# Tridiagonalisation by reflections on eight cores: two scratch columns move to PSUM, one subtraction moves behind the reciprocals

## The chip, the cores and the metric

The kernel runs on the 8 cores of one Trainium2 chip. Every core computes the same eigenproblem and then its own share of the batch, 16 of 128 samples. The time of a run is the device time of the slowest core, in microseconds; lower is better. Engines are called as the profile calls them: PE (matmuls), PEld (its weight loads), DVE (VectorE), ACT (ScalarE), POOL (GpSimd), SP (which only issues transfers here).

## The reference, cut to what matters

From a 120x120 adjacency matrix the reference builds a scaled Laplacian, takes all its eigenvectors `U`, and uses them as the mixing weights of a graph layer with attention over 128 samples of 120x512:

```python
degv = A.sum(axis=0) + A.sum(axis=1) - jnp.diagonal(A)
dinv = jax.lax.stop_gradient(degv ** (-0.5))
Lap = jnp.diag(degv) - A
Ln = dinv[:, None] * Lap * dinv[None, :]
_, U = jnp.linalg.eigh(Ln)
agg = jnp.einsum('vn,bvd->bnd', U, features)
h = jax.nn.relu(agg @ W1 + b1)
out = h @ W2 + b2
...
z = w_y + x
return jnp.einsum('nv,bvd->bnd', U, z) + z
```

Around it stand layer norms, a non-local attention block (softmax, two pooled projections) and a last mixing by `adj * adj`.

## The kernel before, in words

The program is written engine by engine: the order of each engine's instructions is the order in the text, and engines wait for each other through semaphores only. No planner and no cost model has a hand in it. It has four stretches in time: the tridiagonalisation of the scaled Laplacian (118 steps, one after the other); counting sweeps that find the eigenvalues, beside which the first layer norm and the first product of all 16 samples run; the eigenvectors; and then the attention over the 16 samples.

The change lies in the first stretch. Step `k` works on the leading `n = 119 - k` rows; tiles are one column wide there, except `A`, which is `n x n`. Because nearly all operands are single columns, the duration of an instruction is its fixed cost, and the stretch is a long chain of short instructions. One step goes like this:

- PE sums products of the current column over partitions (`dots`, in bank 1) and multiplies `A` by the column (`zcol`, bank 0).
- DVE, in `reflect(k, n)`: reciprocal of the squared length (L437), the sign (L440), ACT takes the square root (L1116), DVE its reciprocal (L450); then `pre`, a pair of half sums, written to `pair_scratch`; `vcol`, for which PE is waiting; `u1_norm` from `root`, `sign` and `pre`; the subtraction `guard` (L460); the reciprocals of the pair (L462); the next reflector `refl[U_HAT:U_AGAIN]` (L465).
- PE multiplies `vcol` by the columns (`proj`, bank 2). DVE then forms `share`, the new diagonal entry `Db`, the next column `refl[COLUMN_A]` (which starts PE's next `dots`), `scale_back` (L475), the gap to the old diagonal (L479, which waits for PE's transpose L1305), `refl[D_COL]` and `refl[GAP_COL]` (L485).
- Beside this a second chain updates `A` by two outer products: POOL `mcol` (L1030, waits for DVE's L485 of the step before), ACT `urow_outer` (L1105), POOL `A1 = A - urow_outer` (L1033), PE's transpose of `mcol` (L1286) and ACT `mrow_outer` (L1109), POOL one column of the new `A` (L1037), POOL the rest (L1039), PE's transposes L1305 and L1307. PE's next `dots` is queued behind these two transposes.

The helper `stt` (L381) issues every `scalar_tensor_tensor`, so six different operations of a step share that line and are told apart by their tiles: `pair_scratch<-reflect_cols,bank` is `pre`; `reflect_cols<-bank,reflect_cols` is `vcol`; `u_norm<-reflect_cols,pair_scratch` is the write of `u1_norm`; `reflect_cols<-reflect_cols,bank` is `share`; `Db<-reflect_cols,bank` is the new diagonal; `refl<-refl,reflect_cols` is the next column. The pair PE `bank<-refl,reflect_cols` x2 is `proj`.

A wait of an engine stands in its own queue, so everything behind it waits too. PSUM bank 5 isn't used in this stretch.

Of the kernel before, what the change touches and what calls it, by code (L numbers as in the profile page):

```python
# [5 lines left out]
def spectral_attention_mix(  # L6
# [17 lines left out]
    ALU = mybir.AluOpType  # L24
# [3 lines left out]
    B, N, D = x.shape  # L28
# [29 lines left out]
    (HALF_SIGN, INV_S, SIGNED_HALF_S, INV_ROOT, ROOT, INV_U1, INV_NORM, V_COL, V_GUARDED, SHARE, GAP, CHANGE) = range(12)  # L58
    GAP_COL, D_COL, U_BESIDE, U_HAT, U_AGAIN, COLUMN_A, A_COLUMN, UNIT, ZERO = range(9)

    ctx = ExitStack()
    with ctx:
        def sb(name, shape, dtype=F32):
            return ctx.enter_context(nc.sbuf_tensor(name, shape, dtype))
# [4 lines left out]
        bank = [ctx.enter_context(nc.psum_tensor(f"bank{i}", [128, 512], F32)) for i in range(8)]  # L69
# [6 lines left out]
        deltaI = sb("deltaI", [N, N])  # L76
# [74 lines left out]
        refl = sb("refl", [N, 9, N])  # L151
# [16 lines left out]
        Db = sb("Db", [N, N])  # L168
# [23 lines left out]
        pair_scratch = sb("pair_scratch", [N, 2])  # L192
# [34 lines left out]
        dve_steps = sem("dve_steps")  # L227
# [16 lines left out]
        a_ready = sem("a_ready")  # L244
# [11 lines left out]
        v_ready = sem("v_ready")  # L256
# [101 lines left out]
        def _(dve):  # L358
# [3 lines left out]
            def here():  # L362
                return at["n"]

            def step(ins):
                at["n"] += 1
                ins.then_inc(dve_steps, 1)
# [12 lines left out]
            def stt(out_, a, s_, b, op0, op1):  # L380
                return dve.scalar_tensor_tensor(out=out_, in0=a, scalar=s_, in1=b, op0=op0, op1=op1)  # L381
# [42 lines left out]
            def reflect(k, n):  # L424
# [7 lines left out]
                (sign, inv_s, signed_half_s, inv_root, root, inv_u1, inv_norm, vcol, guard, share, gap_,  # L432
                 change) = (reflect_cols[0:n, i:i + 1] for i in range(CHANGE + 1))
                pre, am = pair_scratch[0:n, :], refl[0:r, COLUMN_A, n - 1:n]
# [23 lines left out]
                divisors = here()  # L458
                dve.wait_ge(v_ready, k + 1)
                step(dve.tensor_tensor(guard[0:r], deltaI[0:r, r - 1:r], vcol[0:r], op=ALU.subtract))  # L460
                dve.wait_ge(dve_steps, divisors)
                dve.reciprocal(reflect_cols[0:n, INV_U1:INV_NORM + 1], u1_norm[0:n, k, :]).then_inc(inv_u1_ready, 1)  # L462

# [7 lines left out]
                step(stt(Db[0:n, k + 1:k + 2], inv_s, proj[:, 0:1], root, ALU.mult, ALU.mult))  # L471
                measured = here()
                dve.wait_ge(dve_steps, shared)
                stt(refl[0:r, COLUMN_A, r - 1:r], refl[0:r, U_HAT, r - 1:r], share[0:r], guard[0:r], ALU.mult, ALU.add).then_inc(a_ready, 1)
# [1042 lines left out]
```

## Time and profile before

| what | value |
|---|---|
| median of 3 runs | 619.64 us (619.54 to 631.73) |
| profiled execution, device time | 619.32 us |
| its span, slowest core (core 3) | 617.6 us |
| spans of the 8 cores | 614.3 to 617.6 us |
| granted TensorE clock, mean by core | 0.884 to 0.895 |
| DVE busy | 541.3 us, 88% of the span |
| PE / ACT / POOL busy | 422.1 / 299.0 / 227.3 us |
| first reflection starts, last instruction of the last one | about 15.7 us, about 290 us |

Times of the trace count from the span's start. An instruction's row has its start and its duration; a row with x2 has the time from the first one's start to the last one's end. Starts and durations are those of one execution on core 3.

### The profile page before, as it was taken

How to read it: one execution, taken by the hardware profiler on the slowest of the kernel's cores; microseconds unless marked ns; L12 is line 12 of the kernel's file. 1: busy time of each engine (PE TensorE's matmuls, PEld its weight loads, DVE VectorE, ACT ScalarE, POOL GpSimd, SP SyncE). 2: the span in 40 equal slices, each digit the busy share in tenths (PEclk: the TensorE clock that was granted, in tenths of full speed). 3: DMA queues.
4: the chain of work that ended last, by engine and by line, in shares of the span. 5: the costliest groups of instructions: out<-in, count | busy, mean ns of one | idle time of the engine just before them, and what ended most of it. 6: DMA issues, size and time to landing. Idle time of an engine off the chain costs nothing.

```text
span 617.6 us, 10761 instructions; the slowest of 8 cores (614.3 to 617.6 us)
## 1 busy us (share of the span) xinstructions
PE 422.1 (68%) x2334; PEld 323.9 (52%) x2334; DVE 541.3 (88%) x3653; ACT 299.0 (48%) x941; POOL 227.3 (37%) x713
## 2 busy tenths in 40 slices
PE   1898888877766655444177672760158999999993
PEld 0666666555444333222176662650046888888861
DVE  2899999999999999998998989999946888999972
ACT  0344444444444445455386571221014588777782
POOL 7344444444444444433235220001001144455433
PEclk9999999999999999999996585555558999999996
DMA  5900000000000000000000000000000001111112
GB/s 99 230 2 1 2 1 1 2 1 2 1 3 1 2 2 2 1 2 1 1 2 2 1 2 0 2 1 1 0 0 2 0 2 33 33 33 33 28 39 64
DMA packets 7104, 9.69 MB, mean 16 GB/s; under 512 B 2317, under 2 KB 2949, under 8 KB 7039
## 3 DMA queue, kind: packets, MB, share of 16 engines
q1 hardware_dynamic: 7039, 9.01, 6.0%
q14 instruction: 47, 0.39, 0.2%
q8 instruction: 18, 0.29, 0.2%
HBM read 5.07 MB, written 3.93 MB: 15 GB/s over the span
## 4 chain that ended last, share of the span: by engine, by line
DVE 52%; PE 28%; POOL 8%; ACT 6%; issue 5%; POOLq 0%; DVEq 0%; ACTq 0%
DVE inv_pivots L552 7%; PE bank L1269 7%; DVE Qt L556 6%; PE bank L1274 4%; PE bank L1275 4%; PE bank L1276 4%; DVE reflect_cols L381 3%; PE bank L1305 3%; DVE refl L381 2%; DVE u_norm L381 2%; DVE refl L465 2%; DVE reflect_cols L450 2%; DVE reflect_cols L479 2%; DVE Db L381 2%; DVE reflect_cols L437 2%
## 5 line engine op out<-in xcount | busy, mean ns | idle before, releaser
L1121 ACT ACTIVATE refl<-refl,scale_back 118x1 f32<-118x1 f32 (+58 forms) x118 | 34.7, 294 | 105.0 <-DVE scale_back L475 105.0
L1030 POOL TENSOR_SCALAR mcol<-refl 118x1 f32<-118x1 f32 (+58 forms) x118 | 33.4, 283 | 86.6 <-DVE refl L485 86.6
L552 DVE RECIPROCAL inv_pivots<-Qt 120x14 f32<-120x14 f32 x354 | 60.9, 214 | 0.3
L1286 PE MATMUL bank<-ident,mcol 118*118 118x118 f32 (+58 forms) x118 | 38.5, 326 | 30.9 <-POOL mcol L1030 28.9
L1305 PE MATMUL bank<-ident,refl 119*119 119x119 f32 (+58 forms) x118 | 38.9, 329 | 25.5 <-POOL refl L1037 21.8
L1269 PE MATMUL bank<-refl,reflect_cols 119*119 119x2 f32 (+58 forms) x236 | 42.8, 250 | 18.6 <-DVE reflect_cols L381 12.2
L1033 POOL TENSOR_TENSOR A<-A,urow_outer 118x118 f32<-118x118 f32 (+58 forms) x118 | 36.5, 309 | 50.7 <-ACT urow_outer L1105 50.7
L1269 PEld LDWEIGHTS bank<-refl,reflect_cols 119*119 119x119 f32 (+58 forms) x236 | 32.5, 192 | 39.7 <-DVE reflect_cols L381 39.7
L556 DVE TENSOR_TENSOR Qt<-Dl,inv_pivots 120x14 f32<-120x14 f32 x354 | 49.2, 174 | 0.0
L1269 PE MATMUL bank<-refl 119*119 119x6 f32 (+58 forms) x236 | 43.4, 254 | 6.3 <-DVE refl L381 3.7
L1269 PEld LDWEIGHTS bank<-refl 119*119 119x119 f32 (+58 forms) x236 | 32.6, 192 | 25.3 <-DVE refl L381 25.2
L1116 ACT ACTIVATE reflect_cols<-reflect_cols 119x1 f32<-119x1 f32 (+58 forms) x118 | 23.9, 203 | 44.6 <-DVE reflect_cols L437 41.2
L1078 POOL TENSOR_TENSOR hpL<-hp,hpH 121x512 fp32r<-121x512 f32 x16 | 22.2, 1388 | 56.1 <-ACT hpH L1244 56.1
L1269 PE MATMUL bank<-refl,A 119*119 119x1 f32 (+58 forms) x236 | 40.5, 240 | 0.0
L1109 ACT ACTIVATE mrow_outer<-bank,refl 118x118 f32<-118x118 f32 (+58 forms) x118 | 36.1, 306 | 8.8 <-PE bank L1286 2.1
L1286 PEld LDWEIGHTS bank<-ident,mcol 118*118 118x118 f32 (+58 forms) x118 | 17.4, 147 | 40.2 <-POOL mcol L1030 38.2
L1105 ACT ACTIVATE urow_outer<-bank,mcol 118x118 f32<-118x118 f32 (+58 forms) x118 | 35.8, 303 | 4.1 <-POOL mcol L1030 0.4
L1082 POOL TENSOR_TENSOR x2L<-h,x2H 120x512 fp32r<-120x512 f32 x16 | 20.6, 1285 | 46.4 <-ACT x2H L1251 46.4
L1343 PE MATMUL bank<-signs,half 120*120 120x28 bf16 x177 | 18.5, 248 | 27.9 <-ACT signs L1159 27.9
L1269 PEld LDWEIGHTS bank<-refl,A 119*119 119x119 f32 (+58 forms) x236 | 37.2, 212 | 0.0
L1305 PEld LDWEIGHTS bank<-ident,refl 119*119 119x119 f32 (+58 forms) x118 | 17.6, 149 | 35.6 <-POOL refl L1037 35.6
L1039 POOL TENSOR_TENSOR A<-A,mrow_outer 118x118 f32<-118x118 f32 (+58 forms) x118 | 36.2, 307 | 0.2 <-ACT mrow_outer L1109 0.2
(418 smaller groups left out, 1507.4 us busy)
## 6 DMA issues: line engine op xcount, KB each, us to landing
x_all<-in_x_dram SPq DMA_DIRECT2D x4, 960.0 KB, 15.7
out_dram<-o SPq DMA_DIRECT2D x16, 240.0 KB, 2.5
w_s<-in_L_gnn_W_dram SPq DMA_DIRECT2D x2, 256.0 KB
b_s<-in_L_gnn_b_dram SPq DMA_DIRECT2D x1, 240.0 KB
wo_s<-in_L_gnn_wo_w_dram SPq DMA_DIRECT2D x1, 60.0 KB
gwb<-in_L_gnn_g_w_dram SPq DMA_DIRECT2D x1, 60.0 KB
phb<-in_L_gnn_ph_w_dram SPq DMA_DIRECT2D x1, 60.0 KB
thb<-in_L_gnn_th_w_dram SPq DMA_DIRECT2D x1, 60.0 KB
```

The costliest lines, as they stand in the source:

```text
L381: return dve.scalar_tensor_tensor(out=out_, in0=a, scalar=s_, in1=b, op0=op0, op1=op1)
L552: step(dve.reciprocal(inv_pivots[:, s, :], Qt[:, i - 1, s, :]))
L556: step(dve.tensor_tensor(Qt[:, i, s, :], Dl[:, i, s, :], inv_pivots[:, s, :], op=ALU.subtract))
L1030: pool.tensor_scalar(mcol[0:n, :], refl[0:n, GAP_COL, n - 1:n], -0.5, refl[0:n, D_COL, n - 1:n], ALU.mult, ALU.subtract).then_inc(nm_ready, 1)
L1033: pool.tensor_tensor(out=A1[0:n, 0:n], in0=A[0:n, 0:n], in1=urow_outer[0:n, 0:n], op=ALU.subtract).then_inc(A1_ready, 1)
L1039: pool.tensor_tensor(out=A[0:n, 0:n], in0=A1[0:n, 0:n], in1=mrow_outer[0:n, 0:n], op=ALU.subtract).then_inc(A_ready, 1)
L1105: act.activation(urow_outer[0:n, 0:n], bank[6][0:n, 0:n], ACT.Copy, scale=mcol[0:n, :]).then_inc(urow_outer_ready, 1)
L1109: act.activation(mrow_outer[0:n, 0:n], bank[7][0:n, 0:n], ACT.Copy, scale=refl[0:n, U_HAT, n - 1:n]).then_inc(mrow_outer_ready, 1)
L1121: act.activation(refl[0:r, U_BESIDE, r - 1:r], refl[0:r, U_HAT, r - 1:r], ACT.Copy, scale=scale_back[0:r, k + 1:k + 2]).then_inc(beside_re ...
L1269: return te.matmul(dst, lhsT, rhs, start=True, stop=True)
L1286: te.transpose(bank[7][0:n, 0:n], mcol[0:n, :].broadcast_to([n, n]), ident[0:n, 0:n]).then_inc(mrow_done, 1)
L1305: te.transpose(bank[3][0:n, 0:n], refl[0:n, A_COLUMN, n - 2:n - 1].broadcast_to([n, n]), ident[0:n, 0:n]).then_inc(old_diagonal_done, 1)
```

## The change

`pre` (the half sums) and `guard` are no longer tiles in SBUF but columns of PSUM bank 5; `pair_scratch` is gone. `guard` is computed by a `tensor_scalar` with an immediate and a per-partition operand, where it was a `tensor_tensor` of two columns, and it is issued behind the reciprocals L462, where it was ahead of them; the wait for `v_ready` ahead of it is gone. The new diagonal `Db` takes the projection in PSUM as its tensor operand and `inv_s` as its per-partition operand, where it was the other way round. The next column reads `guard` from PSUM.

```diff
-                pre, am = pair_scratch[0:n, :], refl[0:r, COLUMN_A, n - 1:n]
+                pre, guard, am = bank[5][0:n, 0:2], bank[5][0:r, 2:3], refl[0:r, COLUMN_A, n - 1:n]
...
                 step(stt(u1_norm[0:n, k, :], root.broadcast_to([n, 2]), sign, pre, ALU.mult, ALU.add))
-                divisors = here()
-                dve.wait_ge(v_ready, k + 1)
-                step(dve.tensor_tensor(guard[0:r], deltaI[0:r, r - 1:r], vcol[0:r], op=ALU.subtract))
-                dve.wait_ge(dve_steps, divisors)
+                dve.wait_ge(dve_steps, here())
                 dve.reciprocal(reflect_cols[0:n, INV_U1:INV_NORM + 1], u1_norm[0:n, k, :]).then_inc(inv_u1_ready, 1)
+                step(dve.tensor_scalar(guard, vcol[0:r], -1.0, deltaI[0:r, r - 1:r], ALU.mult, ALU.add))
...
-                step(stt(Db[0:n, k + 1:k + 2], inv_s, proj[:, 0:1], root, ALU.mult, ALU.mult))
+                step(stt(Db[0:n, k + 1:k + 2], proj[:, 0:1], inv_s, root, ALU.mult, ALU.mult))
...
-                stt(refl[0:r, COLUMN_A, r - 1:r], refl[0:r, U_HAT, r - 1:r], share[0:r], guard[0:r], ALU.mult, ALU.add).then_inc(a_ready, 1)
+                stt(refl[0:r, COLUMN_A, r - 1:r], refl[0:r, U_HAT, r - 1:r], share[0:r], guard, ALU.mult, ALU.add).then_inc(a_ready, 1)
```

## Rows read from the trace of the kernel before

**Rows 1.** The page, chain that ended last, share of the span by engine.

```profile
DVE 52%; PE 28%; POOL 8%; ACT 6%; issue 5%; POOLq 0%; DVEq 0%; ACTq 0%
```

**Rows 2.** Groups by line, DVE, 14 to 291 us: busy us, mean ns | idle before.

```profile
L381 DVE SCALAR_TENSOR_TENSOR u_norm<-reflect_cols,pair_scratch 119x2 f32<-119x2 f32 (+58 forms) x118 | 34.4, 292 | 0.0
...
L479 DVE TENSOR_SCALAR reflect_cols<-Db,bank 118x1 f32<-118x1 f32 (+58 forms) x118 | 24.5, 208 | 0.4
L381 DVE SCALAR_TENSOR_TENSOR reflect_cols<-reflect_cols,bank 119x1 f32<-119x1 f32 (+58 forms) x118 | 24.4, 207 | 0.2
...
L381 DVE SCALAR_TENSOR_TENSOR refl<-refl,scale_back 118x1 f32<-118x1 f32 (+58 forms) x118 | 24.0, 203 | 0.5 <-issue 0.3
...
L440 DVE TENSOR_SCALAR reflect_cols<-bank 119x1 f32<-119x1 f32 (+58 forms) x118 | 16.2, 137 | 0.0
```

**Rows 3.** Line view of L460 (guard), 193 to 219 us.

```profile
L460 DVE TENSOR_TENSOR reflect_cols<-deltaI,reflect_cols x12: 217/228/240, 193.9 to 217.7; 46x1 f32<-46x1 f32 x1, 45x1 f32<-45x1 f32 x1, 44x1 f32<-44x1 f32 x1, 43x1 f32<-43x1 f32 x1
```

**Rows 4.** Tile view of u_norm, 219 to 288 us.

```profile
L381 DVE SCALAR_TENSOR_TENSOR u_norm<-reflect_cols,pair_scratch x33: 198/199/202, 219.8 to 286.0; 35x2 f32<-35x2 f32 x1, 34x2 f32<-34x2 f32 x1, 33x2 f32<-33x2 f32 x1, 32x2 f32<-32x2 f32 x1
```

**Rows 5.** Timeline, the step with 86 rows: start us, us, engine, line [idle before].

```profile
101.90 0.39 DVE L381 SCALAR_TENSOR_TENSOR u_norm<-reflect_cols,pair_scratch 86x2 f32<-86x2 f32 x1
101.91 0.36 POOL L1033 TENSOR_TENSOR A<-A,urow_outer 86x86 f32<-86x86 f32 x1 [0.45 <-ACT urow_outer L1105]
...
102.03 0.45 PE L1269 MATMUL bank<-refl,reflect_cols 86*86 86x2 f32 x2
...
102.32 0.16 DVE L462 RECIPROCAL reflect_cols<-u_norm 86x2 f32<-86x2 f32 x1
102.39 0.19 POOL L1037 TENSOR_TENSOR refl<-mrow_outer,A 86x1 f32<-86x1 f32 x1
102.52 0.16 DVE L465 TENSOR_TENSOR refl<-refl,reflect_cols 85x2 f32<-85x2 f32 x1
...
102.60 0.21 DVE L381 SCALAR_TENSOR_TENSOR reflect_cols<-reflect_cols,bank 86x1 f32<-86x1 f32 x1
...
102.64 0.37 PE L1305 MATMUL bank<-ident,refl 86*86 86x86 f32 x1 [0.15 <-POOL refl L1037]
...
103.06 0.21 DVE L479 TENSOR_SCALAR reflect_cols<-Db,bank 85x1 f32<-85x1 f32 x1
```

**Rows 6.** Timeline, the next step, 85 rows.

```profile
103.57 0.28 POOL L1030 TENSOR_SCALAR mcol<-refl 85x1 f32<-85x1 f32 x1 [0.66 <-DVE refl L485]
...
103.92 0.31 ACT L1105 ACTIVATE urow_outer<-bank,mcol 85x85 f32<-85x85 f32 x1
...
104.51 0.45 PE L1269 MATMUL bank<-refl,reflect_cols 85*85 85x2 f32 x2 [0.16 <-DVE reflect_cols L381]
...
105.00 0.21 DVE L381 SCALAR_TENSOR_TENSOR reflect_cols<-reflect_cols,bank 85x1 f32<-85x1 f32 x1
...
105.30 0.20 DVE L381 SCALAR_TENSOR_TENSOR refl<-refl,reflect_cols 84x1 f32<-84x1 f32 x1
```

**Rows 7.** Timeline, the step with 41 rows.

```profile
206.83 0.20 DVE L381 SCALAR_TENSOR_TENSOR u_norm<-reflect_cols,pair_scratch 41x2 f32<-41x2 f32 x1
...
207.29 0.18 DVE L465 TENSOR_TENSOR refl<-refl,reflect_cols 40x2 f32<-40x2 f32 x1
```

**Rows 8.** Groups by line, POOL, 193 to 219 us: busy us, mean ns | idle before.

```profile
L1033 POOL TENSOR_TENSOR A<-A,urow_outer 47x47 f32<-47x47 f32 (+11 forms) x12 | 3.6, 300 | 4.9 <-ACT urow_outer L1105 4.9
...
L1039 POOL TENSOR_TENSOR A<-A,mrow_outer 47x47 f32<-47x47 f32 (+11 forms) x12 | 3.2, 266 | 0.0
```

**Rows 9.** Timeline, the step with 14 rows.

```profile
263.60 0.20 DVE L381 SCALAR_TENSOR_TENSOR u_norm<-reflect_cols,pair_scratch 14x2 f32<-14x2 f32 x1
...
264.02 0.17 DVE L465 TENSOR_TENSOR refl<-refl,reflect_cols 13x2 f32<-13x2 f32 x1
264.11 0.20 DVE L381 SCALAR_TENSOR_TENSOR reflect_cols<-reflect_cols,bank 14x1 f32<-14x1 f32 x1
...
264.38 0.20 DVE L381 SCALAR_TENSOR_TENSOR refl<-refl,reflect_cols 13x1 f32<-13x1 f32 x1
```

More of the change, by code:

```diff
@@ L57, in spectral_attention_mix @@
      FIRST_SIGN, FIRST_HEAVIER, HEAVIER_SIGN, SIGN, COLUMNS) = range(23)
-    (HALF_SIGN, INV_S, SIGNED_HALF_S, INV_ROOT, ROOT, INV_U1, INV_NORM, V_COL, V_GUARDED, SHARE, GAP, CHANGE) = range(12)
+    (HALF_SIGN, INV_S, SIGNED_HALF_S, INV_ROOT, ROOT, INV_U1, INV_NORM, V_COL, SHARE, GAP, CHANGE) = range(11)
     GAP_COL, D_COL, U_BESIDE, U_HAT, U_AGAIN, COLUMN_A, A_COLUMN, UNIT, ZERO = range(9)
@@ L191, in spectral_attention_mix @@
         piv = sb("piv", [N, N, 2])
-        pair_scratch = sb("pair_scratch", [N, 2])
         inv_piv = sb("inv_piv", [N, N, 2])
@@ L431, in reflect @@
                 zcol, proj, old_diagonal = bank[0][0:n, 0:1], bank[2][0:n, 0:2], bank[3][0:r, n - 1:n]
-                (sign, inv_s, signed_half_s, inv_root, root, inv_u1, inv_norm, vcol, guard, share, gap_,
+                (sign, inv_s, signed_half_s, inv_root, root, inv_u1, inv_norm, vcol, share, gap_,
                  change) = (reflect_cols[0:n, i:i + 1] for i in range(CHANGE + 1))
-                pre, am = pair_scratch[0:n, :], refl[0:r, COLUMN_A, n - 1:n]
+                pre, guard, am = bank[5][0:n, 0:2], bank[5][0:r, 2:3], refl[0:r, COLUMN_A, n - 1:n]
                 dve.wait_ge(dots_done, k + 1)
```

## The prediction

> **What bounds the kernel now.** I read the chain of waits first. It gives DVE 52% and PE 28% of the span [rows 1], so a nanosecond taken from DVE counts only where DVE is the later of two. The groups by line of the tridiagonal stretch come next [rows 2]: 118 steps, and `u1_norm` has the largest mean of all DVE operations, 292 ns, though it works on two elements per row. Other operations of its kind take 203 and 207 ns. In the last 33 steps it takes 199 [rows 4]. So some 0.09 us per step, 118 x (0.292 - 0.20) = 10.9 us, is something that isn't its own work.
>
> The timeline says what. In the step with 86 rows `u1_norm` starts at 101.90 and ends at 102.29; POOL's L1033 runs from 101.91 to 102.27 [rows 5]. The DVE operation lasts as long as POOL's. With 41 rows `u1_norm` takes 0.20, and it is the subtraction `guard` behind it that is long, 228 ns in the median [rows 7, 3]. With 14 rows neither costs much [rows 9]. Both are operations with two SBUF tensors as inputs, beside a POOL operation that also reads two. Those that have a PSUM operand instead, such as `share`, keep their 207 ns [rows 2]. I take it that a DVE operation with two SBUF tensors waits while POOL works, and the change takes the second SBUF tensor from `u1_norm`, from `guard`, from `Db` and from the next column.
>
> **What the removed wait is worth.** In the step with 86 rows: `u1_norm` would end at 101.90 + 0.20 = 102.10. The reciprocals L462 started 0.03 after its end (102.32 against 102.29), so now at 102.13 or 102.14, and L465 0.20 behind them, at 102.34 instead of 102.52: 0.18 us earlier [rows 5]. But `share`, the next operation, also needs PE's `proj`, which ends at 102.03 + 0.45 = 102.48; about 0.04 later it can start, at 102.52, where it was at 102.60. So 0.08 is left of the 0.18. In the next step `proj` ends at 104.96 and `share` started at 105.00 [rows 6]: nothing is left. There the stretched `Db` gives something: from `share` to the next column is 0.30, against 0.27 with 14 rows [rows 6, 9], so 0.03. The mean of the two steps is 0.055 us per step for the DVE's own loop (next column, `dots`, back to L437). It doesn't matter that the operations are shorter by more.
>
> **What is late next.** The second chain also closes on itself once per step: L485, POOL `mcol`, ACT `urow_outer`, POOL L1033, L1037, PE's transpose L1305, DVE's L479, L485. In the step with 86 rows L1305 ends at 102.64 + 0.37 = 103.01; with the same 0.04 L479 could start at 103.05, and it starts at 103.06, so 0.01 to 0.02 of room [rows 5]. In the step with 85 rows `mcol` ends at 103.85, could be followed at 103.88, and L1105 starts at 103.92: 0.04 of room [rows 6]. Together 0.06 over two steps, 0.03 per step. Nothing in that loop is made faster by the change, and it holds DVE twice, at L479, behind which the next step's L437 is queued, and through PE, where `dots` is queued behind L1305 and L1307. So per step I count the smaller of 0.055 and 0.03. This holds for the steps with 119 to 48 rows, in which L1033 starts ahead of `u1_norm` or with it: 72 steps, 72 x 0.03 = 2.2 us.
>
> **Guard behind the reciprocals.** For the 12 steps with 47 to 36 rows [rows 3] the wait is in `guard`. Take the step with 41 rows: `u1_norm` ends at 207.03, the reciprocals start at 207.065. `guard` is now ahead of L465 in DVE's queue. Behind an operation of about 0.15 us the next one starts after 0.08 (L465 to `share`, 102.52 to 102.60 [rows 5]), and behind one with a per-partition operand after 0.13 (`share` to the next column is two of those, 0.27 [rows 9]). So L465 starts at 207.065 + 0.08 + 0.13 = 207.275 against 207.29: 0.015, up to 0.04 for `share` [rows 7]. I take 0.02, 12 x 0.02 = 0.25 us. In the last 34 steps, at 14 rows: `u1_norm` ends at 263.80, reciprocals at 263.835, L465 at 264.045 against 264.02 [rows 9]. Nothing was waiting for POOL there, and the new order costs 0.02: 34 x 0.02 = 0.7 us lost. Nobody needs `guard` before the next column, some 0.3 us later, so its own length costs nothing; it is its place that costs. The dropped wait for `v_ready` is worth nothing, `vcol` being long done. The swap of operands in `Db` is counted above.
>
> **The PSUM writes.** The trace has no DVE write to PSUM. From below: `pre` can't gain, since `vcol` is issued between it and `u1_norm`, and `guard` is needed late. From above: L479, which reads a column of PSUM as its per-partition operand, takes 208 ns, and L440, with an immediate, 137 [rows 2]; I bound one PSUM access by the difference, 0.07 us. Against it, `share` with two PSUM operands takes 207 ns and an operation all in SBUF 203 [rows 2]. That is the nearest row, and I take 0.
>
> The Trainium skill (VectorE: DVE Perf Modes, the section on the TRN2 errata) has a DVE operation cost 58 cycles plus its elements from SBUF and 120 plus its elements from PSUM; at its 0.96 GHz that is, as an estimate, 65 ns more for each operation moved to a PSUM source, and the sum would come out on the slow side, as in the second rival below. The trace speaks against it for reads, 207 against 203 ns [rows 2]; for writes no row decides.
>
> **Sum.** 2.2 + 0.25 - 0.7 = 1.7 us less than the profiled execution's 619.3, so 617.6. The median is 0.3 above the profiled execution: 617.9.
>
> **Rivals.** (a) *The second chain gives way.* The room that I read is a mean of two steps; the DVE loop alone would take 0.055 in 72 steps: 4.0 + 0.25 - 0.7 = 3.5, 616.1 us. For it: in the early steps much time lies between L485 and L437. Against it: L479 has almost no room in the row.
>
> (b) *PSUM holds the engine; slower.* If each of the two writes keeps DVE 0.07 longer, `vcol` is 0.07 later and so is `proj`, and L465 is 0.14 later. Steps with 119 to 48 rows: 0.055 - 0.07, or 1.1 us lost; the 12 next ones 0.02 - 0.14, 1.4 lost; the last 34 0.02 + 0.14, 5.4 lost. 7.9 us in all: 627.5. It turns the sign from 0.02 us per write on (72 x 0.03 + 12 x (0.02 - 0.04) - 34 x 0.06 is about zero), and it would be worst in the small steps, where DVE has no gaps. Against it speaks `share`.
>
> (c) *The new L465 meets POOL's L1037.* L465 still has two SBUF tensors. It moves from 102.52 to 102.34, and L1037 starts at 102.39 [rows 5], so now POOL may wait. How long: with 47 to 36 rows L1033, issued just behind `u1_norm`, takes 300 ns and L1039, the same shape, 266 [rows 8], so 0.03. That is the whole room of the second chain in the 52 steps with 99 to 48 rows, where L1037 comes at that time. Left are 20 x 0.03 + 0.25 - 0.7, about 0.1 us: 619.5.
>
> (d) *The change doesn't do what it says*: the long `u1_norm` isn't due to its operands. Then only the order of `guard` is left, L465 0.21 behind the reciprocals instead of 0.20, 0.015 in 72 steps and 0.02 in 34: 1.8 us slower, 621.4. Against it: the end of `u1_norm` follows L1033's.
>
> The Trainium skill (SBUF — State Buffer, "Who interferes with whom") has whoever issues first keep a shared read port for the whole instruction, so by it L465 ahead of L1037 would hold POOL for its own length, and (c) would be dearer than my 0.03. The row bears out the direction, 300 against 266 ns [rows 8]; the size is open.
>
> **How the numbers follow.** Forecast 617.9: 0.42. (a) 616.1: 0.20. (c) 619.5: 0.20. (b) 627.5: 0.12. (d) 621.4: 0.06. The range takes in the forecast, (a) and (c), 0.82 together, with about 1.4 us on either side for the sizes: 614.7 to 620.9. Two per cent is 12.4 us, about what a measurement of this kernel can tell from no change. No case goes beyond it. Even all of the 10.9 us of `u1_norm` would not, and (b) passes it only if one PSUM access costs near 0.1 us: faster 0.02, same 0.96, slower 0.02.
>
> **What the profile after would show.** `u1_norm` near 200 ns in every step, and `Db` and the next column never above 210: the port is the cause. `share` starting 0.04 behind the end of `proj` in the large steps: `proj` is what bounds DVE. L479 starting right behind L1305 in every step, no more in every second: the second chain bounds. L465 0.21 behind L462, and a longer step with 14 rows. If the distance from `pre` to `vcol` has grown, or `u1_norm` starts later behind `vcol`, a PSUM write isn't free. L1037 above 190 ns: (c). The prediction is wrong if the small steps lose much more than 0.02, or if the large ones gain more than 0.055, which would mean that the room on PE was larger than I read.

## The result

| | median us | lowest to highest | executions |
|---|---|---|---|
| before | 619.59 | 619.47 to 631.73 | 4 |
| after | 616.44 | 616.39 to 616.69 | 4 |

The ratio is 0.9952 (95% interval 0.9938 to 0.9966): 3.15 us less, within 2%. The forecast was 617.9 with a range of 614.7 to 620.9. The total lies inside the range, but the forecast gain of 1.7 us is little more than half of the measured one, and the last term of the sum has the wrong sign, as the stretches below show. The 631.73 is a disturbed execution, and the ratio leaves it out.

The profiled execution took 616.39 us, its span is 614.6 us on core 6 (before: core 3). All lines of the loop are now one to four lower: the scalar_tensor_tensor operations are L380 (seven a step: the six named above and the write of `refl[D_COL]`, `refl<-refl,scale_back`), the first reciprocal L436, the reciprocals of the norm L458, `guard` L459, the scaled column L462, `scale_back` L472, the old diagonal L476, the gap L482; on POOL L1027, L1030, L1034, L1036; PE's transpose L1302.

The page, chain that ended last, which answers to [rows 1]:

```profile
DVE 46%; PE 28%; POOL 11%; ACT 7%; issue 6%; POOLq 0%; DVEq 0%; ACTq 0%
```

DVE has lost six points of the chain and POOL has won three: the second chain is now the one followed over a longer part. The groups by line, DVE, 14 to 288 us, answer to [rows 2] (busy us, mean ns | idle before):

```profile
L380 DVE SCALAR_TENSOR_TENSOR reflect_cols<-reflect_cols,bank 119x1 f32<-119x1 f32 (+58 forms) x118 | 24.8, 211 | 2.6
L476 DVE TENSOR_SCALAR reflect_cols<-Db,bank 118x1 f32<-118x1 f32 (+58 forms) x118 | 24.8, 210 | 10.6 <-PE bank L1302 5.8
L380 DVE SCALAR_TENSOR_TENSOR Db<-bank,reflect_cols 119x1 f32<-119x1 f32 (+58 forms) x118 | 24.2, 205 | 0.0
...
L380 DVE SCALAR_TENSOR_TENSOR u_norm<-reflect_cols,bank 119x2 f32<-119x2 f32 (+58 forms) x118 | 23.9, 202 | 0.0
L380 DVE SCALAR_TENSOR_TENSOR bank<-reflect_cols,bank 119x2 f32<-119x2 f32 (+58 forms) x118 | 23.5, 199 | 0.0
L380 DVE SCALAR_TENSOR_TENSOR refl<-refl,reflect_cols,bank 118x1 f32<-118x1 f32 (+58 forms) x118 | 23.4, 198 | 0.0
```

`u1_norm` fell from 292 to 202 ns, 10.5 us of busy time. The idle time ahead of the old diagonal, 0.4 us before, is now 10.6 us. That is the shape of the whole result: DVE gives the time back as waiting for PE. The tile view of `u1_norm` (min/median/max ns over all steps) shows that no step is left with a long one:

```profile
L380 DVE SCALAR_TENSOR_TENSOR u_norm<-reflect_cols,bank x118: 194/200/217, 16.5 to 285.5; 119x2 f32<-119x2 f32 x1, 118x2 f32<-118x2 f32 x1, 117x2 f32<-117x2 f32 x1, 116x2 f32<-116x2 f32 x1
```

Here is the step with 86 rows once more, beside [rows 5] (start us, us, engine, line, [idle before]):

```profile
101.59 0.20 DVE L380 SCALAR_TENSOR_TENSOR u_norm<-reflect_cols,bank 86x2 f32<-86x2 f32 x1
...
101.73 0.45 PE L1266 MATMUL bank<-refl,reflect_cols 86*86 86x2 f32 x2
101.76 0.36 POOL L1030 TENSOR_TENSOR A<-A,urow_outer 86x86 f32<-86x86 f32 x1 [0.45 <-ACT urow_outer L1102]
...
101.83 0.16 DVE L458 RECIPROCAL reflect_cols<-u_norm 86x2 f32<-86x2 f32 x1
101.92 0.20 DVE L459 TENSOR_SCALAR bank<-reflect_cols,deltaI 85x1 f32<-85x1 f32 x1
102.03 0.16 DVE L462 TENSOR_TENSOR refl<-refl,reflect_cols 85x2 f32<-85x2 f32 x1
102.22 0.22 DVE L380 SCALAR_TENSOR_TENSOR reflect_cols<-reflect_cols,bank 86x1 f32<-86x1 f32 x1
102.25 0.19 POOL L1034 TENSOR_TENSOR refl<-mrow_outer,A 86x1 f32<-86x1 f32 x1
...
102.49 0.37 PE L1302 MATMUL bank<-ident,refl 86*86 86x86 f32 x1 [0.31 <-POOL refl L1034]
...
102.89 0.21 DVE L476 TENSOR_SCALAR reflect_cols<-Db,bank 85x1 f32<-85x1 f32 x1
```

Three things to see. `proj` ends at 101.73 + 0.45 = 102.18 and `share` starts at 102.22, 0.04 later. L1302 ends at 102.86 and L476 starts at 102.89. And POOL's L1034 starts at 102.25, after L462 is over, and takes 0.19. The chain of waits in the same step, in order of time (start us, us, engine and line):

```profile
100.85 0.08 DVE refl L482
...
101.03 0.29 POOL mcol L1027
...
101.34 0.34 ACT urow_outer L1102
...
101.76 0.36 POOL A L1030
...
102.25 0.20 POOL refl L1034
...
102.49 0.38 PE bank L1302
...
102.89 0.21 DVE reflect_cols L476
103.11 0.13 DVE refl L380
103.23 0.08 DVE refl L482
```

It goes from one L482 to the next without touching `u1_norm`, the reciprocals or `share`: in this step the second chain alone sets the pace, 103.23 - 100.85 = 2.38 us. It isn't this step alone: on all eight cores `share` starts 0.04 us behind the end of `proj` in each of the 52 steps with 99 to 48 rows, and L476 0.04 behind the end of L1302. Before the change 27% of these `share` and 73% of these old diagonals started within 0.07 of them.

**Where the time went, by stretch.** For every step I took the start of its first reciprocal on all eight cores and summed the distances; the number is the median over the cores (they spread by 0.2 to 0.9 us in the total).

```
rows of the step   119-100   99-48   47-36   35-3    all
before               52.78  124.51   26.04  68.54  271.87
after                52.52  123.27   25.66  67.57  269.06
difference           -0.25   -1.24   -0.38  -0.97   -2.82
```

So 1.49 us come from the 72 large steps (0.021 each), 0.38 from the 12 next ones (0.03 each), and 0.97 from the last 33 distances, where I had forecast a loss.

### The profile page after: what moved, and what is told of

Same layout as the page of the kernel before. It is cut to its first block, busy times and chain, and to the rows that moved or that the text cites. A ratio compares the mean times of both kernels' runs of the same rounds, so it can differ in the third digit from the quotient of the medians.

```text
span 614.6 us, 10761 instructions; the slowest of 8 cores (610.9 to 614.6 us)
## 1 busy us (share of the span) xinstructions
PE 407.8 (66%) x2334; PEld 322.3 (52%) x2334; DVE 532.9 (87%) x3653; ACT 303.2 (49%) x941; POOL 226.6 (37%) x713
## 4 chain that ended last, share of the span: by engine, by line
DVE 46%; PE 28%; POOL 11%; ACT 7%; issue 6%; POOLq 0%; DVEq 0%; ACTq 0%
DVE inv_pivots L549 7%; DVE Qt L553 6%; PE bank L1302 5%; PE bank L1271 4%; DVE reflect_cols L476 4%; PE bank L1266 4%; POOL mcol L1027 3%; PE bank L1272 3%; PE bank L1273 3%; PE bank L1283 3%; DVE refl L380 3%; ACT mrow_outer L1106 2%; POOL refl L1034 2%; DVE reflect_cols L380 2%; POOL A L1030 2%
## 5 line engine op out<-in xcount | busy, mean ns | idle before, releaser
L1027 POOL TENSOR_SCALAR mcol<-refl 118x1 f32<-118x1 f32 (+58 forms) x118 | 33.4, 283 | 83.9 <-DVE refl L482 83.9
L1302 PE MATMUL bank<-ident,refl 119*119 119x119 f32 (+58 forms) x118 | 38.9, 330 | 37.1 <-POOL refl L1034 37.1
L1030 POOL TENSOR_TENSOR A<-A,urow_outer 118x118 f32<-118x118 f32 (+58 forms) x118 | 36.0, 305 | 49.9 <-ACT urow_outer L1102 49.9
L1302 PEld LDWEIGHTS bank<-ident,refl 119*119 119x119 f32 (+58 forms) x118 | 17.7, 150 | 47.2 <-POOL refl L1034 47.2
L1266 PE MATMUL bank<-refl 119*119 119x6 f32 (+58 forms) x236 | 39.0, 236 | 3.7 <-DVE refl L380 2.8
L1266 PEld LDWEIGHTS bank<-refl 119*119 119x119 f32 (+58 forms) x236 | 33.9, 198 | 11.6 <-DVE refl L380 8.1
L1036 POOL TENSOR_TENSOR A<-A,mrow_outer 118x118 f32<-118x118 f32 (+58 forms) x118 | 36.1, 306 | 0.2 <-ACT mrow_outer L1106 0.2
```

What stands on the lines that cost most here:

```text
L1027: pool.tensor_scalar(mcol[0:n, :], refl[0:n, GAP_COL, n - 1:n], -0.5, refl[0:n, D_COL, n - 1:n], ALU.mult, ALU.subtract).then_inc(nm_ready, 1)
L1030: pool.tensor_tensor(out=A1[0:n, 0:n], in0=A[0:n, 0:n], in1=urow_outer[0:n, 0:n], op=ALU.subtract).then_inc(A1_ready, 1)
L1036: pool.tensor_tensor(out=A[0:n, 0:n], in0=A1[0:n, 0:n], in1=mrow_outer[0:n, 0:n], op=ALU.subtract).then_inc(A_ready, 1)
L1266: return te.matmul(dst, lhsT, rhs, start=True, stop=True)
L1302: te.transpose(bank[3][0:n, 0:n], refl[0:n, A_COLUMN, n - 2:n - 1].broadcast_to([n, n]), ident[0:n, 0:n]).then_inc(old_diagonal_done, 1)
```

## The experiments

The times of all of them are compared with runs of the kernel before on the same chip (medians 619.37 to 619.56). The stretches of each, as above, as differences to the one trace of the kernel before:

```
rows of the step     119-100   99-48   47-36    35-3    all
after                  -0.25   -1.24   -0.38   -0.97  -2.82
e1 pre alone           +0.22   -0.52   -0.12   -0.09  -0.53
e2 order alone         +0.07   +0.01   -0.04   -0.19  -0.14
e5 Db alone            -0.01   -0.70   -0.11   -0.39  -1.22
e6 pre and Db          -0.11   -1.31   -0.38   -0.44  -2.24
e3 guard ahead         -0.25   -1.24   -0.38   -0.72  -2.61
e10 guard in SBUF      -0.14   -1.35   -0.37   -0.88  -2.76
e7 POOL write only     +0.11   -0.72   -0.25   -0.43  -1.27
e9 short, on before    +1.44   -0.13   +0.03   +0.02  +1.37
e4 short, on after     -1.33   -3.62   -0.53   -0.95  -6.46
e11 no diagonal        -1.43   -4.44   -0.67   -0.93  -7.47
e8 vcol first, on e4   +3.50   -3.61   -0.34   -1.22  -1.65
```

The last column agrees with the medians within 0.3 us (e7, a single execution: 0.4). How far a single entry can be trusted, e4 and e8 show, which run the same code below 100 rows: they differ by 0.01 us with 99 to 48 rows, but by 0.19 and 0.27 in the two columns behind. A difference of some 0.2 us in the last two stretches is therefore not clear of chance by itself.

### The parts one by one

**e1: before, with the half sum `pre` in PSUM.**

```diff
-                pre, am = pair_scratch[0:n, :], refl[0:r, COLUMN_A, n - 1:n]
+                pre, am = bank[5][0:n, 0:2], refl[0:r, COLUMN_A, n - 1:n]
```

> The kernel before with one edit: the half sums go to PSUM. Theory 1 (a DVE operation with two SBUF tensors waits for POOL, and what is won is then held by the second chain): u_norm takes 200 ns in every step; the steps with 119 to 48 rows give 1.2 to 1.5 us (they gave 1.5 in the whole change), the steps below give nothing, because guard still stands ahead of the reciprocals: 618.1 to 618.4. Theory 2 (the gain is one of order, guard's place): 619.6, no change. Theory 3 (a PSUM write keeps DVE longer): the distance from the half sums to vcol grows over 0.11 us and the last 34 steps lose.

Measured: 619.09 us, ratio 0.999 (0.998 to 1.0001). The groups by line of e1, DVE, 16 to 68 us (the first 20 steps):

```profile
L381 DVE SCALAR_TENSOR_TENSOR Db<-reflect_cols,bank 119x1 f32<-119x1 f32 (+19 forms) x20 | 5.6, 282 | 0.0
L460 DVE TENSOR_TENSOR reflect_cols<-deltaI,reflect_cols 118x1 f32<-118x1 f32 (+19 forms) x20 | 5.4, 271 | 0.0
...
L381 DVE SCALAR_TENSOR_TENSOR u_norm<-reflect_cols,bank 119x2 f32<-119x2 f32 (+19 forms) x20 | 4.3, 214 | 0.0
```

and the same view of the kernel before:

```profile
L381 DVE SCALAR_TENSOR_TENSOR u_norm<-reflect_cols,pair_scratch 119x2 f32<-119x2 f32 (+19 forms) x20 | 8.0, 399 | 0.0
L381 DVE SCALAR_TENSOR_TENSOR Db<-reflect_cols,bank 119x1 f32<-119x1 f32 (+19 forms) x20 | 5.2, 258 | 0.0
...
L460 DVE TENSOR_TENSOR reflect_cols<-deltaI,reflect_cols 118x1 f32<-118x1 f32 (+19 forms) x20 | 2.9, 147 | 0.0
```

`u1_norm` went from 399 to 214 ns, and `guard` right behind it from 147 to 271: the wait passed to the next operation with two SBUF tensors. The part that looks like the whole change is worth half a microsecond by itself, and the large steps, which were to give 1.2 to 1.5 us, give 0.30.

**e2: before, with its two-tensor `guard` issued behind the reciprocals.**

```diff
                 step(stt(u1_norm[0:n, k, :], root.broadcast_to([n, 2]), sign, pre, ALU.mult, ALU.add))
-                divisors = here()
-                dve.wait_ge(v_ready, k + 1)
-                step(dve.tensor_tensor(guard[0:r], deltaI[0:r, r - 1:r], vcol[0:r], op=ALU.subtract))
-                dve.wait_ge(dve_steps, divisors)
+                dve.wait_ge(dve_steps, here())
                 dve.reciprocal(reflect_cols[0:n, INV_U1:INV_NORM + 1], u1_norm[0:n, k, :]).then_inc(inv_u1_ready, 1)
+                step(dve.tensor_tensor(guard[0:r], deltaI[0:r, r - 1:r], vcol[0:r], op=ALU.subtract))
```

> The kernel before with one edit: guard, still a tensor_tensor of two SBUF columns, is issued behind the reciprocals. By the prediction's own account (0.13 us of DVE time ahead of L465 in every step) the last 34 steps lose 0.7 us and the large ones some 1 us: 621. By what the profile after shows (L465 starts 0.19 behind the reciprocals, as soon as they are done, and the last 34 steps gained 0.96 us) the last 46 steps gain 1.0 to 1.3 us and the large ones nothing: 618.4.

Measured: 619.28 us, ratio 0.9994 (0.9984 to 1.0004). The interval takes in no change. Neither expectation came: not the loss (621), nor the gain of 1.0 us or more in the last 46 steps. The stretches show nothing above 0.07 us in the larger steps, and the small ones 0.19 us shorter, which is no more than e4 and e8 differ by there.

**e5: before, with the operands of `Db` exchanged.**

```diff
-                step(stt(Db[0:n, k + 1:k + 2], inv_s, proj[:, 0:1], root, ALU.mult, ALU.mult))
+                step(stt(Db[0:n, k + 1:k + 2], proj[:, 0:1], inv_s, root, ALU.mult, ALU.mult))
```

> The kernel before with one edit: Db takes the projection in PSUM as its tensor. Theory 1 (the port, and what is won passes on): Db no longer exceeds 215 ns, the steps with 119 to 80 rows give 0.02 to 0.05 us each, u_norm stays long, the last 34 steps nothing: 618.8 to 619.3. Theory 2 (the last 34 steps' 0.96 us came from Db): these steps give 0.5 us or more alone.

Measured: 618.03 us, ratio 0.9978 (0.9969 to 0.9988). The smallest edit of the diff is worth more alone (1.2 us of the stretch) than `pre` alone (0.5). Of this, 0.39 lies in the small steps, between the two expectations (nothing, or 0.5 and more): `Db` fell from 209 to 199 ns there in the mean. With 35 to 25 rows that is in part POOL's doing, 216 ns before and up to 254; with 24 to 3 rows `Db` is never above 206 before, and still the next column follows it after 129 ns instead of 135. And `u1_norm`, which was to stay long, fell in the 52 steps with 99 to 48 rows from 330 to 236 ns in the mean, with its operands untouched: L1033, which started 0.005 us behind it in the median, now starts 0.09 behind it, and `guard` is long instead (150 to 212 ns).

**e6: e1 and e5 together.**

> The kernel before with two edits: half sums in PSUM, and Db's operands swapped; guard as before. With the half sums alone the wait came back in Db (288 ns in the large steps). Theory 1: with both, u_norm and Db are at 200 to 215 ns, the next column isn't stretched because its own 205 ns outlast POOL's L1039, and the steps with 119 to 48 rows give the whole 1.5 us of the change, the later ones at most 0.4: 617.7 to 618.2. Theory 2 (guard's new form or place is what the large steps gain by): no better than the half sums alone, 619.1.

Measured: 617.05 us, ratio 0.9962 (0.9949 to 0.9975). The stretch gained 2.24, more than 0.53 + 1.22 = 1.75: the parts don't add up. The groups by line of e6, DVE, 16 to 68 us:

```profile
L381 DVE SCALAR_TENSOR_TENSOR refl<-refl,reflect_cols 118x1 f32<-118x1 f32 (+19 forms) x20 | 5.6, 278 | 0.0
```

With `Db` free (212 ns), the wait moved one operation on, to the next column, 218 ns before and 278 here. I had not expected that.

### Guard's place

**e3: after, with the new `guard` ahead of the reciprocals.** **e10: after, with `guard` behind them and in SBUF.**

```diff
+                divisors = here()
+                dve.wait_ge(v_ready, k + 1)
+                step(dve.tensor_scalar(guard, vcol[0:r], -1.0, deltaI[0:r, r - 1:r], ALU.mult, ALU.add))
-                dve.wait_ge(dve_steps, here())
+                dve.wait_ge(dve_steps, divisors)
                 dve.reciprocal(reflect_cols[0:n, INV_U1:INV_NORM + 1], u1_norm[0:n, k, :]).then_inc(inv_u1_ready, 1)
-                step(dve.tensor_scalar(guard, vcol[0:r], -1.0, deltaI[0:r, r - 1:r], ALU.mult, ALU.add))
```

```diff
-                pre, guard, am = bank[5][0:n, 0:2], bank[5][0:r, 2:3], refl[0:r, COLUMN_A, n - 1:n]
+                pre, guard, am = bank[5][0:n, 0:2], pair_scratch[0:r, 0:1], refl[0:r, COLUMN_A, n - 1:n]
```

> The changed kernel with guard, in its new form, put ahead of the reciprocals again. If guard's place is what the small steps gained by: 0.8 to 1.0 us slower than the changed kernel in the last 46 steps, the large ones the same because proj and the second chain hold them: 617.3. If the place is neutral and the gain there came from its operands: 616.4.

> The changed kernel with guard in an SBUF column again, its form and place as changed; the next column then has two SBUF tensors. Theory 1 (port): the next column is stretched by POOL's L1036 to 250 ns or more in the steps with 119 to 70 rows, where the second chain hides nearly all of it: 0.1 to 0.6 us slower than the changed kernel, 616.5 to 617.0. Theory 2 (a write to PSUM costs DVE as much as it spares): the same or faster, 616.0 to 616.4.

Measured: e3 616.83 us, ratio 0.9949 (0.9932 to 0.9966); e10 616.49 us, ratio 0.9954 (0.9939 to 0.9969). Neither can be told from the whole change by its time. The stretches put e3's loss, 0.2 us, into the small steps alone, where as much is not clear of chance. What is clear there is one distance: with the new `guard` ahead of them the reciprocals start 248 ns behind `u1_norm`, with it behind them 230. In e10 the next column is stretched in the first 20 steps, groups by line of e10, DVE, 16 to 68 us:

```profile
L381 DVE SCALAR_TENSOR_TENSOR refl<-refl,reflect_cols,pair_scratch 118x1 f32<-118x1 f32 (+19 forms) x20 | 5.6, 280 | 0.0
```

280 ns against 205 in the kernel after, and still the stretch there is within 0.11 us of the whole change: the second chain covers it. Moving `guard` to PSUM is worth nothing that the times or the stretches can show.

### What the long operations wait for

**e7: before, with POOL's L1033 turned into an operation that only writes.** This kernel leaves the subtraction of the first outer product out.

```diff
-                    pool.tensor_tensor(out=A1[0:n, 0:n], in0=A[0:n, 0:n], in1=urow_outer[0:n, 0:n], op=ALU.subtract).then_inc(A1_ready, 1)
+                    pool.memset(A1[0:n, 0:n], 0.5).then_inc(A1_ready, 1)
```

> The kernel before with POOL's L1033 turned into a memset of the same tile: it writes SBUF and reads nothing. This leaves the first outer product out of the update of A. Theory 1 (the wait is for the port by which both read): u_norm, still with two SBUF tensors, takes 200 ns in every step. Theory 2 (any POOL work on SBUF beside it, or PE and ACT working at that time, stretches it): u_norm stays above 300 ns in the large steps.

Measured: 618.53 us, one execution. The tile view of `u1_norm` and the line view of L1033 in e7 (min/median/max ns):

```profile
L381 DVE SCALAR_TENSOR_TENSOR u_norm<-reflect_cols,pair_scratch x118: 198/203/216, 16.5 to 287.3; 119x2 f32<-119x2 f32 x1, 118x2 f32<-118x2 f32 x1, 117x2 f32<-117x2 f32 x1, 116x2 f32<-116x2 f32 x1
```

```profile
L1033 POOL MEMSET A<- x118: 88/141/198, 19.1 to 289.4; 118x118 f32 x1, 117x117 f32 x1, 116x116 f32 x1, 115x115 f32 x1
```

`u1_norm` still reads two SBUF tensors here, and it is never above 216 ns. So L1033 was what held it. What it doesn't tell is whether it is L1033's reading or its length: in the first 20 steps the memset ends 0.15 us behind the start of `u1_norm` in the median, where the subtraction ended 0.40 behind it, and an operation that waited for 0.15 would still be done after its 0.21. From DVE's side the operands decide, for in e1 and in the kernel after `u1_norm` takes 214 ns beside a L1033 (L1030) of full length. `Db`, which runs beside L1039, and that still reads, stays long in e7: 278 ns in the mean of the first 20 steps, 257 before.

The Trainium skill (SBUF — State Buffer, "Who interferes with whom") says that a DVE instruction with two SBUF inputs contends with a GpSimd instruction that reads SBUF and not with one that only writes, and that a DVE instruction with at most one SBUF input, outside its two-port modes, doesn't contend. The trace agrees with the first (399 ns beside the reading L1033) and the last (214 ns beside a POOL operation of some 0.4 us); for a POOL operation that only writes, the length of the memset leaves it open.

### The second chain

**e4: after, with PE's transpose of the old diagonal cut to the last 1 to 32 rows.** **e11: after, with L476 not waiting for the transpose.** e11 leaves the old diagonal out of the gap; the transpose still runs.

```diff
-                te.transpose(bank[3][0:n, 0:n], refl[0:n, A_COLUMN, n - 2:n - 1].broadcast_to([n, n]), ident[0:n, 0:n]).then_inc(old_diagonal_done, 1)
+                first = (n - 1) // 32 * 32
+                te.transpose(bank[3][0:n, 0:n - first], refl[first:n, A_COLUMN, n - 2:n - 1].broadcast_to([n - first, n]), ident[first:n, first:n]).then_inc(old_diagonal_done, 1)
```

```diff
-                zcol, proj, old_diagonal = bank[0][0:n, 0:1], bank[2][0:n, 0:2], bank[3][0:r, n - 1:n]
+                zcol, proj, old_diagonal = bank[0][0:n, 0:1], bank[2][0:n, 0:2], zeros[0:r, 0:1]
...
-                dve.wait_ge(old_diagonal_done, k + 1)
+                dve.wait_ge(acol_ready, k + 1)
```

> The changed kernel with one edit on PE: the transpose for the old diagonal (only its last column is read) takes the last 1 to 32 rows instead of all n. Theory 1 (the second chain, POOL to L1302 to L476, now bounds the steps with 119 to about 36 rows): the transpose is 0.1 to 0.3 us shorter there, L476 starts that much earlier, and the steps gain until DVE's own loop bounds, 2 to 3 us in all: 613.5 to 614.5. Theory 2 (DVE's own loop through proj bounds already): 616.4. Theory 3 (PE loses time where the shape of the array in use changes): slower, over 617.

> The changed kernel with L476 reading a column of zeros and waiting for POOL's column instead of PE's full transpose of it, which still runs. This leaves the old diagonal out of the new column. Theory 1 (it is L476's wait for the transpose, in the second chain, that holds the large steps): as fast as with the short transpose, 612.5 to 613.5. Theory 2 (it is PE's queue, with two transposes ahead of dots): little gain, 615.5 to 616.4.

Measured: e4 612.81 us (612.72 to 613.09), ratio 0.9885 (0.9864 to 0.9907), the fastest kernel that computes the reference, 3.6 us under the kernel after; e11 612.13 us, one execution. The line view of the transpose, 16 to 68 us, first of the kernel after, then of e4 (min/median/max ns):

```profile
L1302 PE MATMUL bank<-ident,refl x20: 405/471/544, 17.1 to 67.4; 119*119 119x119 f32 x1, 118*118 118x118 f32 x1, 117*117 117x117 f32 x1, 116*116 116x116 f32 x1
```

```profile
L1303 PE MATMUL bank<-ident,refl x20: 241/306/386, 17.1 to 66.2; 23*119 23x23 f32 x1, 22*118 22x22 f32 x1, 21*117 21x21 f32 x1, 20*116 20x20 f32 x1
```

The groups by line, DVE, of the same stretch, the kernel after and then e4:

```profile
L476 DVE TENSOR_SCALAR reflect_cols<-Db,bank 118x1 f32<-118x1 f32 (+19 forms) x20 | 4.4, 218 | 3.4 <-PE bank L1302 2.0
...
L472 DVE TENSOR_TENSOR scale_back<-reflect_cols 119x1 f32<-119x1 f32 (+19 forms) x20 | 4.2, 212 | 0.0
```

```profile
L476 DVE TENSOR_SCALAR reflect_cols<-Db,bank 118x1 f32<-118x1 f32 (+19 forms) x20 | 4.3, 216 | 0.0
...
L436 DVE RECIPROCAL reflect_cols<-bank 118x1 f32<-118x1 f32 (+19 forms) x20 | 3.4, 168 | 4.5 <-PE bank L1266 4.5
```

The idle time ahead of L476 is gone (3.4 to 0.0 us), and DVE now waits 4.5 us ahead of the step's first reciprocal, for `dots`. The first group shows something else: `scale_back`, one of those that the change leaves with two SBUF tensors, takes 212 ns in the kernel after, where it took 146 in the same stretch before. The wait has moved on to it. e11 takes the wait away and leaves PE's queue as it is: it gains 1.0 us more of the stretch than e4. So it was the wait at L476, not PE's queue, that held the large steps.

**e9: the same short transpose on the kernel before.**

> The kernel before with the short transpose alone. Theory 1 (before the change the large steps were held by the loop that goes POOL L1033, u_norm, L465, L479, L485, POOL mcol; the transpose was late only in every second step, by 0.03 us): 0.3 to 1 us less, 618.4 to 619.1, against 3.6 us on top of the change. Theory 2 (the transpose was the bound all along, and the change has nothing to do with what it gives): 3 us or more, 616.5 or less.

Measured: 620.74 us, ratio 1.0022 (1.0012 to 1.0033): 0.2% slower, by more than its interval. Nothing that I had written down allows for that. The groups by line, DVE, 16 to 68 us, of the kernel before and then of e9:

```profile
L465 DVE TENSOR_TENSOR refl<-refl,reflect_cols 118x2 f32<-118x2 f32 (+19 forms) x20 | 3.3, 163 | 0.7
```

```profile
L465 DVE TENSOR_TENSOR refl<-refl,reflect_cols 118x2 f32<-118x2 f32 (+18 forms) x19 | 5.0, 266 | 0.6
```

The timeline of e9, the step with 110 rows:

```profile
41.14 0.40 DVE L381 SCALAR_TENSOR_TENSOR u_norm<-reflect_cols,pair_scratch 110x2 f32<-110x2 f32 x1
...
41.75 0.41 POOL L1039 TENSOR_TENSOR A<-A,mrow_outer 110x110 f32<-110x110 f32 x1
41.77 0.41 DVE L465 TENSOR_TENSOR refl<-refl,reflect_cols 109x2 f32<-109x2 f32 x1
```

L465 stands 0.63 us behind the start of a long `u1_norm`, and with the short transpose POOL's L1039 begins just ahead of it. L465 grows from 163 (before) to 266 ns in the mean. The edit that takes 3.6 us off the kernel after costs the kernel before 1.4 us of the stretch.

**e8: e4, with `vcol` ahead of the root and the half sum in the first 20 steps.**

```diff
+                if k < 20:
+                    dve.wait_ge(z_done, k + 1)
+                    dve.wait_ge(dve_steps, scaled)
+                    stt(vcol, zcol, change, inv_root, ALU.add, ALU.mult).then_inc(v_ready, 1)
...
-                dve.wait_ge(z_done, k + 1)
-                stt(vcol, zcol, change, inv_root, ALU.add, ALU.mult).then_inc(v_ready, 1)
+                if k >= 20:
+                    dve.wait_ge(z_done, k + 1)
+                    stt(vcol, zcol, change, inv_root, ALU.add, ALU.mult).then_inc(v_ready, 1)
```

> The kernel with the short transpose and one more edit, in the first 20 steps alone: vcol is issued ahead of root and the half sums. It is 0.19 us earlier and u_norm 0.12 later. Theory 1 (with the second chain shortened, proj bounds DVE in the first steps): share moves from 1.46 to 1.40 or 1.41 us of the step, the first 20 steps give 0.05 us each, 1.0 in all: 611.8. Theory 2 (these steps are held by something behind share, such as PE's transposes ahead of dots): no change, 612.8. Theory 3 (DVE's own operations bound them): slower, up to 0.12 x 20 = 2.4 us, 615.2.

Measured: 617.73 us, ratio 0.9974 (0.9963 to 0.9985), which is 4.9 us more than e4 and 2.5 beyond the worst that I had allowed (615.2). The stretches agree with that size, and put it where the edit is: 52.78 + 3.50 = 56.28 against 51.45 us. The timeline of e8, the step with 110 rows:

```profile
41.80 0.22 DVE L380 SCALAR_TENSOR_TENSOR reflect_cols<-bank,reflect_cols 110x1 f32<-110x1 f32 x1
...
42.25 0.22 DVE L380 SCALAR_TENSOR_TENSOR u_norm<-reflect_cols,bank 110x2 f32<-110x2 f32 x1
...
42.62 0.42 POOL L1041 TENSOR_TENSOR A<-A,mrow_outer 110x110 f32<-110x110 f32 x1
...
42.70 0.36 DVE L467 TENSOR_TENSOR refl<-refl,reflect_cols 109x2 f32<-109x2 f32 x1
```

The step begins at 41.25. `vcol` comes 0.55 behind that, 0.08 earlier than in e4 (0.63 in the median); `u1_norm` comes 1.00 behind it, 0.24 later, and so the scaled column L467 starts inside POOL's L1041 and ends with it. In the mean of the 20 steps `share` starts 1.72 us into the step instead of 1.47. Without POOL in the way it could start 0.08 behind L467's start (1.45), at 1.53: an estimate that puts 0.06 us of the 0.25 on the order itself and 0.19 on meeting POOL. So this order would not have gained either way, and whether an earlier `proj` helps when nothing else is put off stays open.

## Why the prediction was right, and where it was wrong

**Right: what the long operation is.** The cause was a DVE operation with two SBUF tensors beside POOL's. `u1_norm` is 194 to 217 ns in every step of the kernel after, and a shorter operation of POOL's (e7) does the same from the other side. (d) is out: it had `u1_norm` stay long, and 1.8 us lost by the order alone; the order alone (e2) costs nothing. One figure is off: `Db`, which was never to exceed 210 ns, reaches 214.

**Right: what is left of it.** In the large steps `share` was to start 0.04 behind `proj`, and does. The mean starts behind the step's first reciprocal, all cores, in the 52 steps with 99 to 48 rows, say how far the gain got (ns):

```
               before   after
u1_norm           755     752
reciprocals      1123     990
scaled column    1318    1186
share            1399    1330
next column      1686    1596
old diagonal     1913    2024
gap              2180    2286
next step        2395    2371
```

0.13 us of gain at the scaled column are 0.07 at `share`, where `proj` takes part of it (forecast: 0.04 in the mean of two steps); 0.09 at the next column; and behind the transpose nothing. What the step keeps, 0.024, is that DVE goes from the gap straight into the next step (0.085 instead of 0.215).

**Right with a size off: the second chain.** The room was to be 0.03 per step in 72 steps, 2.2 us. It was 0.021, 1.49 us: 0.024 in the 52 steps and 0.013 in the first 20. Taken from a mean of two steps, that is near, but the two steps (86 and 85 rows) don't stand for the first 20: there the old diagonal started within 0.07 us of the transpose's end in 95% of the steps already before the change. In the 52 steps it started 0.061 behind it in the mean and now starts 0.038 behind it; these 0.023 are their whole gain. That the room is set by the transpose, e4 and e11 show: with it widened, 4.95 and 5.87 us come out of the same 72 steps instead of 1.49. With that (a) falls, too, although its 616.1 lies nearer to the measured 616.44 than my 617.9 does: the DVE loop alone could have had more than its 0.055 (e11: 5.87/72 = 0.08), but the second chain didn't give way.

**Wrong: "in the last 34 steps ... the new order costs 0.02: 34 x 0.02 = 0.7 us lost".** They gained 0.97. This is the step of the prediction that failed. The miss, 1.7 us, is as large as the whole gain that I had forecast. That the total stayed inside the range is luck in part: the large steps gave 0.7 us less than their term, and so took back some of the miss. The mean distances between starts in these steps, all cores (ns), show what went wrong:

```
                                     before   after     e3
u1_norm to reciprocals                  245     230    248
reciprocals to scaled column            184     192    178
scaled column to share                   87      79     82
share to Db                             131     131    131
Db to next column                       138     129    129
next column to scale_back               130     122    123
scale_back to old diagonal               70      78     76
whole step                             2077    2049   2055
```

First the place. From u1_norm to the scaled column it was 429 ns before and is 422 now: 7 less instead of 20 more. I had priced `guard`'s stay ahead of the scaled column with the 0.13 us between two scalar_tensor_tensor operations; with the spacing of 0.08 behind the reciprocals that made 0.21. The reciprocals are followed by the scaled column after 0.192.

Second, "Nothing was waiting for POOL there". `guard` was, with 35 to 3 rows in the kernel before; behind the reciprocals (e2) it isn't. The line views of L460, 219 to 288 us of the kernel before and 217 to 287 us of e2 (min/median/max ns):

```profile
L460 DVE TENSOR_TENSOR reflect_cols<-deltaI,reflect_cols x33: 141/191/213, 219.9 to 286.1; 34x1 f32<-34x1 f32 x1, 33x1 f32<-33x1 f32 x1, 32x1 f32<-32x1 f32 x1, 31x1 f32<-31x1 f32 x1
```

```profile
L460 DVE TENSOR_TENSOR reflect_cols<-deltaI,reflect_cols x34: 125/127/132, 218.0 to 286.1; 35x1 f32<-35x1 f32 x1, 34x1 f32<-34x1 f32 x1, 33x1 f32<-33x1 f32 x1, 32x1 f32<-32x1 f32 x1
```

Where `guard` took 190 ns or more, in half of these steps on all cores, the reciprocals started 254 ns behind `u1_norm`; in the others 235, and in e2 233. In the step with 14 rows that I read, `guard` took 0.18 us and the reciprocals started 0.24 behind. So ahead of the reciprocals `guard` cost next to nothing by its place, and some 20 ns where POOL made it long. Of the 15 ns between 245 and 230, e2 gives 12, and the half sum in PSUM 4 (e1: 241).

Third the operands. I gave the exchange in `Db` and the PSUM `guard` no worth where POOL is not in the way. But the distance behind `Db` fell by 9 ns and the one behind the next column by 8, 0.56 us in 33 steps, of which 8 ns are lost again ahead of the old diagonal. The exchange in `Db` (e5) gives all of the 9 and 3 of the 8, the PSUM `guard` the other 4 or so (e10, with `guard` in SBUF: 126 ns against 122). The part that isn't POOL's can be told from the rows: with 24 to 3 rows, where `Db` wasn't held (206 ns at most), the distance behind it fell from 135 to 129 ns. The 8 ns lost again are the second chain's: in a third of these steps, all of them with 35 to 21 rows, L476 starts right behind the end of L1302, 94 ns behind `scale_back`; in the others 70. Otherwise DVE goes from one operation into the next in this table, with some 1.1 us of idle time in 33 steps, so there every nanosecond counts. Why these operations are shorter with a PSUM tensor, no run here shows.

The 8 ns less between the scaled column and `share` go with a shorter scaled column, 151 ns in the mean instead of 160. e2 leaves it at 160, e3 has 155, e10 151: it takes `guard`'s new form as well as its place, and why stays open.

**Right: the PSUM writes.** I took zero with a bound of 0.07 us. From `pre` to `vcol` it is 115 ns before and after, from `vcol` to `u1_norm` 129 in both, and from the reciprocals over `guard` to the scaled column 193 with `guard` in SBUF (e10) as in PSUM. The write itself shows as a longer operation, 194 ns against 185 in the last 33 steps, with no follower that is later. (b) is out. The Trainium skill (VectorE: DVE Perf Modes, the section on the TRN2 errata) would have put some 65 ns, an estimate, on each read that moved to PSUM; `u1_norm` takes 195 ns with it and 199 without [rows 4], so the trace doesn't show it here.

**Right for another reason: (c) didn't come.** L1034 stays at 186 ns in the median. I left (c) a chance of 0.20 because L465 would have stood at the moment at which L1037 starts. It moved, but so did POOL: L1034 starts at 102.25, when L462 is over, because the second chain now runs later beside DVE: in the 52 steps L1030 starts 0.15 us behind `u1_norm` in the median, where L1033 started 0.005 behind it. What did come was a relative of it that I had not named: DVE's own `scale_back` behind POOL's L1036, up to 330 ns in the large steps, line view of the kernel after, 15 to 120 us:

```profile
L472 DVE TENSOR_TENSOR scale_back<-reflect_cols x41: 151/219/330, 17.6 to 119.6; 119x1 f32<-119x1 f32 x1, 118x1 f32<-118x1 f32 x1, 117x1 f32<-117x1 f32 x1, 116x1 f32<-116x1 f32 x1
```

It costs nothing visible: in the first 20 steps it starts at 1.85 us of the step and L476, behind it, at 2.23 with the transpose.

**What stays open.** Whether an earlier `vcol` would help once the transpose is short (e8 doesn't say); and the 0.2 us between the sum of the stretch (2.82) and the spans (617.6 to 614.6), which lie outside these steps or between the cores that the profiler chose.

## What to carry to other kernels

A DVE operation with two SBUF tensors that POOL holds up hands its wait, once freed, to the next operation of the same kind, so take the second SBUF tensor from the whole row of them and look at what is left at the end of it. A loop that closes over two chains gives only the room of the other chain: find that room first, and if it is small, widen it together with the change; the short transpose was worth +1.4 us on one kernel and -3.6 us on the other. In a stretch where one engine has next to no gap, read distances and durations over many steps, not at one step: the median duration of `guard` would have told what the one row hid, and 10 to 20 ns decide the sign there.

## What the runs showed that I had not expected

- A DVE tensor_scalar that writes one PSUM column takes 190 ns in the small steps, but holds the next operation only 0.11 us. The timeline of the kernel after, the step with 15 rows:

```profile
259.17 0.15 DVE L458 RECIPROCAL reflect_cols<-u_norm 15x2 f32<-15x2 f32 x1
259.26 0.19 DVE L459 TENSOR_SCALAR bank<-reflect_cols,deltaI 14x1 f32<-14x1 f32 x1
259.37 0.16 DVE L462 TENSOR_TENSOR refl<-refl,reflect_cols 14x2 f32<-14x2 f32 x1
```

- An operation can become longer because something else becomes faster: in e9 L465 grew by 0.10 us when PE's transpose was cut (0.47 to 0.31 us in the medians of the kernel after and e4).
- A short head start decides. In the kernel before, with 119 to 100 rows, L1033 starts 24 ns ahead of `u1_norm` in the median, and `u1_norm` takes 412 ns; with 47 to 36 rows it starts 41 ns behind it, and `u1_norm` takes 202 ns, though L1033 goes on for 0.14 us after its end. Over all steps and cores: where `u1_norm` started 0.04 us or more ahead of L1033 it took at most 214 ns, where it was less than 0.02 ahead, or behind, at least 301. To be first by 0.01, as with 86 rows [rows 5], was not enough.
- `vcol` ahead of the root, behind two waits of its own (e8), starts 0.55 behind the beginning of the step. The reciprocal whose place it took starts at 0.44 in the kernel before. What of the 0.11 is the waits' own, the runs don't separate.
